# Twelve transformer layers on one core: the norm's pieces and the AV copy moved in VectorE's order, the context contraction cut into 128 + 64 rows

## The chip, the cores and the metric

One core of a Trainium2 chip runs the whole forward pass in one launch. The metric is the device time of that launch in microseconds, the median of several runs. Engines: TensorE (PE in the profile; its weight loads are PEld), VectorE (DVE), ScalarE (ACT), GpSimd (POOL) and SyncE (SP), which issues the transfers.

## The reference

A decoder of four blocks on x of 8 x 256 tokens x 256 features, with a context of 8 x 256 x 192. Each block adds self-attention, cross-attention on the context, and a feed-forward part, each on the normalised x:

```python
x = x + _L0_attn_ref(_layernorm(x), Wq, bq, Wk, bk, Wv, bv, Wo, bo)
x = x + _L0_xattn_ref(_layernorm(x), ctx_768, ...)   # k = ctx @ Wk, v = ctx @ Wv: 192 contracted
x = x + _L0_ffn_ref(_layernorm(x), ...)
...
def _L2_xattn_ref(x, context, Wq, Wk, Wv, Wo, bo):    # 16 heads of 64
    q, k, v = split(x @ Wq), split(context @ Wk), split(context @ Wv)
    attn = softmax(einsum('bhid,bhjd->bhij', q, k) * SCALE)
    return merge(einsum('bhij,bhjd->bhid', attn, v)) @ Wo + bo
```

All arithmetic is float32. Attention layers by number: 0 (16 heads of 16, window mask), 1 (context, 8 heads of 32), 3, 4 (context, 16 of 64), 5, 6 (16 of 16), 7 (context, 16 of 64), 9 (16 of 64, causal), 10 (context, 8 of 64). Layers 2, 8 and 11 are a mixer and two expert layers.

## The kernel before

The attention layers 0, 1, 4, 6, 7, 9 and 10 run in `chain` (line 433), in four chains: [0, 1], [4], [6, 7], [9, 10]. Every layer is four **units**, one for each pair of sequences (512 tokens), 28 units in all. A unit has G slots for each of its two sequences, 2G in all (`NS`; G is 8, but 4 in layers 1 and 10), with two heads to a slot. The slots of a chain are numbered g without a break, and each engine walks through them in an order written out by hand; semaphores join them.

**TensorE in slot g** (lines 636 to 737): a lump of projections if the slot has one; the scores of slot g (line 675, two heads of `dh` rows in different row ranges, into PSUM banks 2(g%2) and 2(g%2)+1); the product of probabilities and V of slot g - 3 (line 701, "AV", bank 6); the transposes of the probabilities of slot g - 2 (line 713, banks 4 and 5); in output slots the product with Wo (line 726, bank 7); in the last two slots of a unit the transposes of the next unit's h (line 630, bank 7). Masked layers also multiply a mask in (line 667).

**VectorE in slot g** (lines 795 to 835): the copy of the AV product of slot g - 4 into OT, if a chunk of 128 features ends there (line 801; in every slot where two heads fill 128 partitions); its share of the copies of the lump; the row maxima of the scores (line 812), with the reciprocals of the row sums of slot g - 1 between the two (line 816); the copy of the first transposed probabilities, PT (line 822); in output slots the addition to X (line 827); in slots g1 - 8 to g1 - 3 of a unit, one of six **norm pieces** for the next unit (`norm_piece`, line 352): 0 and 1 take statistics (line 318), 2 and 3 work out the inverse root in small steps, each waiting for the one before, 4 and 5 apply it (line 335) into h. In slot g0 - 2 half of hT is copied (line 509). ScalarE takes the exponentials (line 584), the second PT copy (line 593), its copies of the lump and the other half of hT (line 513). GpSimd multiplies with the reciprocals (line 550).

**Lumps.** Slot g0 of a unit starts with the Q and K groups, slot g0 + 3 with the V groups. A group is one PSUM bank of 128 x up to 512, over two matmuls (`KD` = 2): for Q and non-context K and V 128 rows each of hT, for a context layer 96 rows each of the transposed context cT (`kr`). A float32 matmul is recorded as two instructions. Q and K alternate, q0 k0 q1 k1 and so on; Q is copied by VectorE, K by ScalarE, V by the two in turn (all by VectorE where it has a bias). Groups go round three banks (`group_bank`), so group n waits for the copy of group n - 3 (`wait_copied`), and the scores after a lump wait for the last but two and last but one. The layers with 16 heads of 64 have 8 Q, 8 K and 8 V groups, layer 10 has 4 of each, the others 2, 2 and 4. Layers 0 and 6 are **wide**: VectorE copies each Q group twice, and each V group in two parts.

SyncE loads the context of the next unit once all projections of the present one are done (line 522).

Of the kernel before, what the change touches and what calls it, by code (L numbers as in the profile page):

```python
# [13 lines left out]
P = 128  # L14
B, S, D = 8, 256, 256
# [16 lines left out]
class Attn:  # L32


    def __init__(self, name, heads, dh, scale, ctx=False, mask=None, kv_heads=None, qkv_bias=False,
# [25 lines left out]
        for key, n in (("wq", KD * (2 * D if normed else nq)), ("wk", 0 if normed else KD * nq),  # L61
                       ("wv", KD * self.NV), ("wo", self.NC * D),
                       ("bq", self.nch if qkv_bias and not normed else 0),
                       ("bk", self.nch if qkv_bias and not normed else 0),
                       ("bqk", 2 * D if normed else 0), ("bv", self.NV if qkv_bias else 0),
                       ("bo", D if out_bias else 0), ("lnw", KD if normed else 0),
                       ("lnb", KD if normed else 0), ("wg", D if selected else 0)):
            self.at[key] = (at, n)
            at += n
# [324 lines left out]
class Unit:  # L394


    def __init__(self, layer, pair, index, g0, n0, v0, a0, c0):
# [12 lines left out]
        self.tiles = [(kt, qt) for kt in range(2) for qt in range(2) if not (self.masked and kt > qt)]  # L410

# [21 lines left out]
def chain(k, layers):  # L433
# [81 lines left out]
    with nc.Block() as block:  # L515
        @block.sync
        def _(sp):
            for u in units:
                if u.L.ctx:
                    if u.index:  # L520
                        sp.wait_ge(k.prod_ready, u.n0)
                    sp.dma_start(k.cT[0:CR, :, :], k.dram["ctxT"][u.pair]).then_inc(k.ctx_in, 16)
# [31 lines left out]
        def _(act):  # L554
            def evacuate(u, n):
# [3 lines left out]
                act.wait_ge(k.prod_ready, u.n0 + n + 1)  # L559
# [39 lines left out]
        def _(pe):  # L599
            seven = None  # L600

            def group(u, n):
                kind, c, engine = u.groups[n]
                L, A, kr = u.L, u.L.at, u.L.kr
                out = k.ps[:, group_bank(u, n), :]
                kv_in = k.cT if L.ctx else k.hT
                for m in range(KD):
# [4 lines left out]
                    elif kind == "k":  # L612
                        w = k.w(u.layer, "wk", A, kr).rearrange("p (c n) -> p c n", c=KD)
                        i = nc.tensor.matmul(out, w[:, m, c * P:(c + 1) * P], kv_in[0:kr, m, :],  # L614
                                             start=m == 0, stop=m == KD - 1)
                    else:
                        t, c0 = c
                        nv = min(BANK, L.NV)
                        w = k.w(u.layer, "wv", A, kr).rearrange("p (c n) -> p c n", c=KD)
                        i = nc.tensor.matmul(out[:, 0:nv], kv_in[0:kr, m, t * P:(t + 1) * P], w[:, m, c0:c0 + nv],  # L620
                                             start=m == 0, stop=m == KD - 1)
                i.then_inc(k.prod_ready, 1)

# [12 lines left out]
            for g in range(SLOTS):  # L636
# [8 lines left out]
                for m, n in enumerate(groups):  # L645
# [6 lines left out]
                    group(u, n)  # L652
# [87 lines left out]
        def _(dve):  # L740
            def evacuate(u, n):
# [3 lines left out]
                dve.wait_ge(k.prod_ready, u.n0 + n + 1)  # L745
# [1377 lines left out]
def _pack_attn(L, a):  # L2123
# [13 lines left out]
    else:  # L2137
# [5 lines left out]
        if L.out_bias:  # L2143
            bo = a[n + "bo"]
    parts = [_rows(wq), _rows(_copies(wk, L), L.kr),
             _rows(wv, L.kr), _rows(wo)]
# [8 lines left out]

def _layout(a):

    out = {"x": a["x"].reshape(NPAIR, TT, P, D).transpose(2, 0, 1, 3),
           "ctxT": a["ctx_768"].reshape(NPAIR, 2 * S, KD, CR).transpose(0, 3, 2, 1)}
# [25 lines left out]
```

## Time and profile before

| | us |
|---|---|
| median of 3 runs (3682.74 to 3683.53) | 3683.01 |
| the profiled execution | 3683.24 |
| its span, first to last instruction | 3681.5 |
| TensorE busy | 3166.7 (86%) |
| VectorE busy | 1782.1 (48%) |
| ScalarE busy | 1327.5 (36%) |
| GpSimd busy | 917.8 (25%) |

Busy time is the time in which at least one instruction of an engine ran. Matmuls are pipelined: the recorded time of one reaches beyond the start of the next, so the pace of a stretch is read from starts, not from durations. A row of the timeline merges a run of instructions of one line; "xN" is their number. "[0.26 <-DVE work L801]" means that the engine was idle for 0.26 us and what released it. The waits list gives the total, the number and the longest of such idle times.

### The profile page before, as it was taken

What the parts mean: (1) busy time and instruction counts of PE and PEld (TensorE: products, weight loads), DVE (VectorE), ACT (ScalarE), POOL (GpSimd) and SP (SyncE); (2) the same over time, 40 slices, a digit from 0 to 9 for tenths busy, and PEclk for the clock granted to TensorE, in tenths of its full rate; (3) what the DMA queues carried; (4) which work ended last, traced back from release to release, by engine and by line L of the source; (5) the groups of instructions that cost most, each with busy time, mean ns of one, the idle gap of its engine ahead of it and who ended that gap; (6) DMA issues with size and microseconds to landing.
All of it is one profiled execution on the core that took longest, in us unless ns stands there. A gap on an engine that the chain in (4) does not pass through costs nothing. (4 is left out here: it accounts for less than half of the span.)

```text
span 3681.5 us, 46318 instructions
## 1 busy us (share of the span) xinstructions
PE 3166.7 (86%) x16268; PEld 1950.5 (53%) x16268; DVE 1782.1 (48%) x4590; ACT 1327.5 (36%) x4388; POOL 917.8 (25%) x775
## 2 busy tenths in 40 slices
PE   8999858878899997879999999899999998962994
PEld 4555545555455564446655555564455555541662
DVE  5666674444445454546755444336444455451002
ACT  4555423333334442326654444300333444310110
POOL 3444300000223231114433222200222233223003
PEclk9999978888999996569999999999999999976997
DMA  1000010000000000010000000220000000041112
GB/s 49 1 5 18 22 44 3 0 0 0 22 5 1 5 1 15 0 47 1 1 5 28 5 5 1 107 100 0 25 1 1 1 5 11 5 183 48 58 57 80
DMA packets 18688, 89.05 MB, mean 24 GB/s; under 512 B 2286, under 2 KB 10701, under 8 KB 15040
## 3 DMA queue, kind: packets, MB, share of 16 engines
q1 hardware_dynamic: 15424, 79.03, 5.6%
q0 software_dynamic: 3072, 7.50, 0.7%
q8 instruction: 114, 1.87, 0.2%
q14 instruction: 78, 0.64, 0.1%
HBM read 72.74 MB, written 14.68 MB: 24 GB/s over the span
## 5 line engine op out<-in xcount | busy, mean ns | idle before, releaser
L550 POOL TENSOR_TENSOR Pb<-Pb,rs 128x256 f32<-128x256 f32 (+1 forms) x343 | 462.6, 1359 | 1029.1 <-DVE rs L816 1028.6
L812 DVE TENSOR_REDUCE nm<-ps 128x2 f32<-128x512 f32 x768 | 516.4, 673 | 193.2 <-PE ps L675 190.4
L584 ACT ACTIVATE Pb<-ps,nm 128x256 f32<-128x256 f32 (+1 forms) x1028 | 458.7, 454 | 369.9 <-DVE nm L812 366.6
L701 PE MATMUL ps<-PT,work 128*64 128x256 f32 (+3 forms) x3072 | 388.6, 372 | 77.3 <-DVE work L801 75.1
L675 PE MATMUL ps<-work 64*128 64x256 f32 (+3 forms) x3072 | 411.3, 384 | 3.7 <-ACT Pb L584 3.7
L550 POOL TENSOR_TENSOR work<-work,rs 128x1024 f32<-128x1024 f32 (+2 forms) x169 | 228.8, 1364 | 461.4 <-DVE rs L816 461.3
L701 PEld LDWEIGHTS ps<-PT,work 128*64 128x64 f32 (+1 forms) x3072 | 177.5, 125 | 272.7 <-DVE work L801 152.8
L675 PEld LDWEIGHTS ps<-work 64*128 64x128 f32 (+1 forms) x3072 | 249.4, 185 | 136.2 <-issue 104.4
L610 PE MATMUL ps<-hT,arena 128*128 128x512 f32 x544 | 265.8, 611 | 42.8 <-ACT hT L513 36.3
L822 DVE COPY PT<-ps 128x512 f32<-128x512 f32 (+1 forms) x384 | 248.1, 646 | 96.2 <-PE ps L713 95.9
L584 ACT ACTIVATE work<-ps,nm 128x256 f32<-128x256 f32 (+1 forms) x508 | 226.9, 454 | 167.2 <-DVE nm L812 165.9
L713 PE MATMUL ps<-ident,Pb 128*128 128x128 f32 x1884 | 263.9, 282 | 3.0 <-POOL Pb L550 3.0
L593 ACT ACTIVATE PT<-ps 128x512 f32<-128x512 f32 (+1 forms) x384 | 215.7, 562 | 102.6 <-PE ps L713 101.9
L713 PEld LDWEIGHTS ps<-ident,Pb 128*128 128x128 f32 x1884 | 202.8, 142 | 86.6 <-issue 81.6
L726 PE MATMUL ps<-arena,work 128*128 128x256 f32 x1088 | 244.4, 379 | 2.5 <-DVE work L801 2.5
L753 DVE TENSOR_SCALAR work<-ps 128x512 f32<-128x512 f32 x112 | 77.4, 691 | 324.5 <-PE ps L610 324.5
L726 PEld LDWEIGHTS ps<-arena,work 128*128 128x128 f32 x1088 | 202.3, 190 | 29.4 <-issue 4.2
L584 ACT ACTIVATION_READ_ACCUMULATOR Pb<-ps,nm 128x1 f32 x1028 | 207.1, 201 | 0.0
L610 PEld LDWEIGHTS ps<-hT,arena 128*128 128x128 f32 x544 | 103.3, 194 | 169.7 <-issue 165.5
L563 ACT ACTIVATE work<-ps 128x512 f32<-128x512 f32 x112 | 66.9, 597 | 340.8 <-PE ps L614 340.8
L614 PE MATMUL ps<-cT,arena 96*128 96x512 f32 x352 | 167.5, 598 | 0.6 <-DMA cT<-ctxT 0.6
L620 PE MATMUL ps<-arena,cT 96*128 96x512 f32 (+1 forms) x384 | 154.6, 558 | 0.1
(291 smaller groups left out, 4263.6 us busy)
## 6 DMA issues: line engine op xcount, KB each, us to landing
work<-moe SPq DMA_DIRECT2D x10, 2048.0 KB, 26.8
arena<-moe SPq DMA_DIRECT2D x6, 2048.0 KB, 13.3
arena<-w SPq DMA_DIRECT2D x2, 4224.0 KB, 13.1
cT<-ctxT SPq DMA_DIRECT2D x16, 384.0 KB, 3.4
arena<-w SPq DMA_DIRECT2D x1, 4096.0 KB, 13.6
xb<-work SPq DMA_DIRECT2D x2, 2048.0 KB, 9.1
Pb<-xb SPq DMA_DIRECT2D x8, 512.0 KB, 4.7
arena<-w SPq DMA_DIRECT2D x2, 1282.0 KB, 5.4
```

Of the source, the lines that this page charges most:

```text
L550: i = nc.gpsimd.tensor_tensor(x, x, inv.unsqueeze(3).to_broadcast(list(x.shape)), ALU.mult)
L584: nc.scalar.activation(P_of(g)[:, m, 0:keys], k.ps[:, 2 * (g % 2) + j, q * S:q * S + keys], ACT.Exp, bias=k.nm[:, g % 16, m:m + 1], accum_ ...
L593: nc.scalar.activation(x.seen(k.PT[:, g % 2, 1, :]), x.seen(k.ps[:, 5, :]), ACT.Copy).then_inc(k.pT_copied_a, 1)
L610: i = nc.tensor.matmul(out, w[:, m, c * P:(c + 1) * P], k.hT[:, m, :], start=m == 0, stop=m == KD - 1)
L614: i = nc.tensor.matmul(out, w[:, m, c * P:(c + 1) * P], kv_in[0:kr, m, :], start=m == 0, stop=m == KD - 1)
L620: i = nc.tensor.matmul(out[:, 0:nv], kv_in[0:kr, m, t * P:(t + 1) * P], w[:, m, c0:c0 + nv], start=m == 0, stop=m == KD - 1)
L675: i = nc.tensor.matmul(k.ps[:, 2 * (g % 2) + j, q * S:q * S + keys], QT[r, 2 * c + b if L.wide else c, a * S + q * P:a * S + (q + 1) * P], ...
L701: i = nc.tensor.matmul(k.ps[r0:r0 + (L.VW if L.wide else L.dh), 6, q0:S], v, k.PT[:, (g - 3) % 2, j, kt * S:(kt + 1) * S - q0], start=star ...
L713: i = nc.tensor.transpose(k.ps[:, 4 + j, o:o + P], P_of(g - 2)[:, 2 * j + qt, kt * P:(kt + 1) * P], k.ident[:])
L726: i = nc.tensor.matmul(k.ps[:, 7, q * D:(q + 1) * D], OT(x)[:, c, o:o + P], wo[:, c, :], start=c == 0, stop=c == L.NC - 1)
L812: nc.vector.tensor_reduce(k.nm[:, g % 16, 2 * j:2 * j + 2], src, AX.X, ALU.max, negate=True).then_inc(k.negmax_ready, 1)
L822: nc.vector.tensor_copy(x.seen(k.PT[:, g % 2, 0, :]), x.seen(k.ps[:, 4, :])).then_inc(k.pT_copied_v, 1)
```

## The change

Three things inside `chain`, and the layout of the context and its weights:

- VectorE's norm pieces 0 to 3 for the next unit stand between its copies in the lumps of the present one (`ahead`); pieces 4 and 5 come together at the end of slot g0 + 4 (in layer 9, which adds h itself, g0 + G + 4).
- The AV copy of slot g - 3 stands in slot g, after the row maxima and before the PT copy, instead of at the head of slot g + 1.
- In context layers two K or V groups are made together (`group_pair`): each one's first 128 rows in a full matmul, then the last 64 rows of the one from partitions 0 to 63 and of the other from 64 to 127, where the context and the weights have a second copy. The copies of both wait for both (`ready`). The order in all chained layers is q0 q1 k0 k1 q2 q3 and so on; V goes through the tokens first.

```diff
-        for c in range(L.nch):
-            qk += [("q", c, "v"), ("k", c, "a")]
-        vv = [(t, c) for t in range(TT) for c in range(0, L.NV, BANK)]
+        for c in range(0, L.nch, 2):
+            qk += [("q", c, "v"), ("q", c + 1, "v"), ("k", c, "a"), ("k", c + 1, "a")]
+        vv = [(t, c) for c in range(0, L.NV, BANK) for t in range(TT)]
...
+    def paired(self, n):
+        return self.L.ctx and self.groups[n][0] != "q"
+    def ready(self, n):
+        return self.n0 + (n // 2 * 2 + 2 if self.paired(n) else n + 1)
...
-                    sp.dma_start(k.cT[0:CR, :, :], k.dram["ctxT"][u.pair]).then_inc(k.ctx_in, 16)
+                    sp.dma_start(k.cT[:], k.dram["ctxT"][u.pair]).then_inc(k.ctx_in, 16)
...
-                act.wait_ge(k.prod_ready, u.n0 + n + 1)
+                act.wait_ge(k.prod_ready, u.ready(n))
...
+            def group_pair(u, n):
+                kind, c, engine = u.groups[n]
+                L, A = u.L, u.L.at
+                out = [k.ps[:, group_bank(u, n + b), :] for b in range(2)]
+                half = [slice(64 * b, 64 * b + 64) for b in range(2)]
+                if kind == "k":
+                    w = k.w(u.layer, "wk", A)
+                    at = L.nch * P + c // 2 * P
+                    for b in range(2):
+                        nc.tensor.matmul(out[b], w[:, (c + b) * P:(c + b + 1) * P], k.cT[:, 0, :], start=True, stop=False)
+                    for b in range(2):
+                        nc.tensor.matmul(out[b], w[half[b], at:at + P], k.cT[half[b], 1, :],
+                                         start=False, stop=True).then_inc(k.prod_ready, 1)
+                else:
...
+                    for b in range(2):
+                        nc.tensor.matmul(out[b][:, 0:nv], k.cT[:, 0, (t + b) * P:(t + b + 1) * P], w[:, 0, c0:c0 + nv],
+                                         start=True, stop=False)
+                    for b in range(2):
+                        nc.tensor.matmul(out[b][:, 0:nv], k.cT[half[b], 1, (t + b) * P:(t + b + 1) * P],
+                                         w[half[b], 1, c0:c0 + nv], start=False, stop=True).then_inc(k.prod_ready, 1)
...
                     if m >= 3:
                         wait_copied(u, n - 3)
                     elif group_bank(u, n) == 7:
                         pe.wait_ge(*seven)
-                    group(u, n)
+                    if not u.paired(n):
+                        group(u, n)
+                    elif n % 2:
+                        group_pair(u, n - 1)
...
+            def ahead(u, n):
+                if u.L.nch >= 4:
+                    return {0: (0,), 2: (1,), 4: (2,), 6: (3,)}.get(n, ())
+                return {1: (0, 1), 2: (2,), u.QK: (3,)}.get(n, ())
...
             for g in range(SLOTS):
-                if 0 <= g - 4 < LAST:
-                    x, s = step[g - 4], g - 4 - step[g - 4].g0
-                    if x.ends(s):
-                        a, c = divmod(s // x.L.CS, x.L.NC)
-                        dve.wait_ge(k.av_ready, g - 3)
-                        nc.vector.tensor_copy(OT(x)[:, c, a * S:(a + 1) * S], k.ps[:, 6, 0:S]).then_inc(k.av_normed, 1)
                 u, groups = lump(g)
...
                 for n in groups:
                     if u.groups[n][2] == "v":
                         evacuate(u, n)
+                    for part in ahead(u, n):
+                        norm_part(u, part)
...
+                if 0 <= g - 3 < LAST:
+                    x, s = step[g - 3], g - 3 - step[g - 3].g0
+                    if x.ends(s):
+                        a, c = divmod(s // x.L.CS, x.L.NC)
+                        dve.wait_ge(k.av_ready, g - 2)
+                        nc.vector.tensor_copy(OT(x)[:, c, a * S:(a + 1) * S], k.ps[:, 6, 0:S]).then_inc(k.av_normed, 1)
                 if 0 <= g - 2 < LAST:
...
-                if g < LAST:
-                    part = g - step[g].g1 + 8
-                    if 0 <= part < 6:
-                        norm_part(step[g], part)
+                if g < LAST and g == step[g].g0 + (step[g].L.G + 4 if step[g].L.res_h else 4):
+                    norm_part(step[g], 4)
+                    norm_part(step[g], 5)
```

On the host, the context is stored as its first 128 features and a doubled copy of the last 64 (512 KB for a unit instead of 384), the value weights likewise, and the key weights as 128 rows and, for two chunks together, 64 + 64 rows.

## Rows read from the trace of the kernel before

**Rows 1.** Busy time by stage, 1912 to 2367 us: layer 7, with its columns.

```profile
core 0: us, PE busy (x) PEld busy (x) DVE busy (x) ACT busy (x) POOL busy (x), PEclk, DMA share, GB/s
...
1912.00:2367.00 455.00, 432.39 (x2248) 259.20 (x2248) 212.01 (x479) 193.55 (x630) 133.02 (x73) 1.00 0.03 8
```

**Rows 2.** Waits, whole span: who waited for whom, total us, times, longest.

```profile
PE ps L701 <- DVE work L801: 75.1, 112, 1.3
...
PE ps L610 <- ACT hT L513: 36.3, 24, 1.7
```

**Rows 3.** TensorE's waits in the tails of chains, 436:449, 1376:1390 and 3251:3263.

```profile
PE ps L701 <- DVE work L801: 1.2, 1, 1.2
...
PE ps L701 <- DVE work L801: 1.4, 2, 0.7
...
PE ps L701 <- DVE work L801: 1.9, 2, 1.2
```

**Rows 4.** Timeline of a plain slot of layer 4: start, us, engine, line, operation.

```profile
1002.61 1.14 PE L675 MATMUL ps<-work 64*128 64x256 f32 x8
...
1002.89 0.41 DVE L801 COPY work<-ps 128x256 f32<-128x256 f32 x1
...
1003.68 1.09 PE L701 MATMUL ps<-PT,work 128*64 128x256 f32 x8
...
1004.47 0.66 DVE L812 TENSOR_REDUCE nm<-ps 128x2 f32<-128x512 f32 x1
...
1005.40 0.69 DVE L822 COPY PT<-ps 128x512 f32<-128x512 f32 x1 [0.27 <-PE ps L713]
1005.73 0.49 PE L675 MATMUL ps<-work 64*128 64x256 f32 x2
```

**Rows 5.** Timeline of TensorE, only what starts between 1002.60 and 1002.63.

```profile
1002.61 0.49 PE L675 MATMUL ps<-work 64*128 64x256 f32 x2
```

**Rows 6.** Timeline of layer 4, a slot behind norm piece 2.

```profile
1124.81 0.37 DVE L375 BATCH_NORM_AGGREGATE mv<-st 128x2 f32<-128x6 f32 x4
...
1126.22 0.16 DVE L366 SCALAR_TENSOR_TENSOR rstd<-rt,rstd 128x4 f32<-128x4 f32 x1
...
1126.77 1.09 PE L701 MATMUL ps<-PT,work 128*64 128x256 f32 x8 [1.10 <-DVE work L801]
```

**Rows 7.** Timeline of layer 4, behind an output product.

```profile
1139.71 1.14 PE L675 MATMUL ps<-work 64*128 64x256 f32 x8
1139.89 0.69 DVE L827 TENSOR_TENSOR X<-ps,res 128x512 f32<-128x512 f32 x1 [6.72 <-PE ps L726]
1140.50 0.72 DVE L335 TENSOR_SCALAR h<-X,mv,rstd 128x256 f32<-128x256 f32 x2
```

**Rows 8.** Timeline of layer 4, end of a Q/K lump.

```profile
964.40 1.88 PE L614 MATMUL ps<-cT,arena 96*128 96x512 f32 x4
...
964.60 0.69 DVE L753 TENSOR_SCALAR work<-ps 128x512 f32<-128x512 f32 x1 [2.75 <-PE ps L610]
...
966.22 1.56 PE L675 MATMUL ps<-work 64*128 64x256 f32 x11
```

**Rows 9.** Timeline of layer 4, a V lump to the next scores.

```profile
1078.04 13.90 PE L620 MATMUL ps<-arena,cT 96*128 96x512 f32 x32
...
1079.95 0.69 DVE L776 COPY work<-ps 128x512 f32<-128x512 f32 x1 [1.14 <-PE ps L620]
1081.67 0.60 ACT L567 ACTIVATE work<-ps 128x512 f32<-128x512 f32 x1 [1.93 <-PE ps L620]
...
1091.86 1.14 PE L675 MATMUL ps<-work 64*128 64x256 f32 x8
```

**Rows 10.** Timeline of TensorE in layer 0, behind a V lump.

```profile
161.27 0.59 PE L667 MATMUL ps<-mask_window,identb 128*128 128x512 bf16 x2 [0.18 <-DVE work L768]
```

**Rows 11.** Timeline of TensorE in layer 1, the V lump.

```profile
326.90 3.80 PE L620 MATMUL ps<-arena,cT 96*128 96x256 f32 x16
```

**Rows 12.** Timeline of TensorE, the first groups of chain [4].

```profile
933.39 3.75 PE L610 MATMUL ps<-hT,arena 128*128 128x512 f32 x4 [0.73 <-ACT hT L513]
937.70 3.78 PE L614 MATMUL ps<-cT,arena 96*128 96x512 f32 x4 [0.55 <-DMA cT<-ctxT]
```

More of the change, by code:

```diff
@@ L60, in __init__ @@
         nq = self.nch * P
-        for key, n in (("wq", KD * (2 * D if normed else nq)), ("wk", 0 if normed else KD * nq),
+        for key, n in (("wq", KD * (2 * D if normed else nq)),
+                       ("wk", 0 if normed else nq + nq // 2 if ctx else KD * nq),
                        ("wv", KD * self.NV), ("wo", self.NC * D),
@@ L603, in group @@
                 kind, c, engine = u.groups[n]
-                L, A, kr = u.L, u.L.at, u.L.kr
+                L, A = u.L, u.L.at
                 out = k.ps[:, group_bank(u, n), :]
-                kv_in = k.cT if L.ctx else k.hT
                 for m in range(KD):
@@ L612, in group @@
                     elif kind == "k":
-                        w = k.w(u.layer, "wk", A, kr).rearrange("p (c n) -> p c n", c=KD)
-                        i = nc.tensor.matmul(out, w[:, m, c * P:(c + 1) * P], kv_in[0:kr, m, :],
+                        w = k.w(u.layer, "wk", A).rearrange("p (c n) -> p c n", c=KD)
+                        i = nc.tensor.matmul(out, w[:, m, c * P:(c + 1) * P], k.hT[:, m, :],
                                              start=m == 0, stop=m == KD - 1)
@@ L618, in group @@
                         nv = min(BANK, L.NV)
-                        w = k.w(u.layer, "wv", A, kr).rearrange("p (c n) -> p c n", c=KD)
-                        i = nc.tensor.matmul(out[:, 0:nv], kv_in[0:kr, m, t * P:(t + 1) * P], w[:, m, c0:c0 + nv],
+                        w = k.w(u.layer, "wv", A).rearrange("p (c n) -> p c n", c=KD)
+                        i = nc.tensor.matmul(out[:, 0:nv], k.hT[:, m, t * P:(t + 1) * P], w[:, m, c0:c0 + nv],
                                              start=m == 0, stop=m == KD - 1)
                 i.then_inc(k.prod_ready, 1)
+            def group_pair(u, n):
+                kind, c, engine = u.groups[n]
+                L, A = u.L, u.L.at
+                out = [k.ps[:, group_bank(u, n + b), :] for b in range(2)]
[9 more added lines that the diff above has]
+                else:
+                    t, c0 = c
+                    nv = min(BANK, L.NV)
+                    w = k.w(u.layer, "wv", A).rearrange("p (c n) -> p c n", c=KD)
+                    for b in range(2):
[4 more added lines that the diff above has]
+                                         w[half[b], 1, c0:c0 + nv], start=False, stop=True).then_inc(k.prod_ready, 1)
             def wait_copied(u, n):
@@ L744, in evacuate @@
                 src = k.ps[:, group_bank(u, n), :]
-                dve.wait_ge(k.prod_ready, u.n0 + n + 1)
+                dve.wait_ge(k.prod_ready, u.ready(n))
                 if kind == "q" and L.wide:
@@ L2144, in _pack_attn @@
             bo = a[n + "bo"]
-    parts = [_rows(wq), _rows(_copies(wk, L), L.kr),
-             _rows(wv, L.kr), _rows(wo)]
+    wk = _copies(wk, L)
+    parts = [_rows(wq), _context_keys(wk) if L.ctx else _rows(wk), _context_values(wv) if L.ctx else _rows(wv), _rows(wo)]
     if L.qkv_bias:
@@ L2153, in _pack_attn, with _context, _context_keys, _context_values @@
     return np.concatenate(parts, axis=1)
+def _context(c):
+    c = c.reshape(NPAIR, 2 * S, DC).transpose(0, 2, 1)
+    return np.stack([c[:, 0:P], np.concatenate([c[:, P:], c[:, P:]], axis=1)], axis=2)
+def _context_keys(w):
+    low = w[P:].reshape(DC - P, -1, 2, P)
+    return np.concatenate([w[0:P], low.transpose(2, 0, 1, 3).reshape(P, -1)], axis=1)
+def _context_values(w):
+    return np.concatenate([w[0:P], np.concatenate([w[P:], w[P:]], axis=0)], axis=1)
 def _layout(a):
     out = {"x": a["x"].reshape(NPAIR, TT, P, D).transpose(2, 0, 1, 3),
-           "ctxT": a["ctx_768"].reshape(NPAIR, 2 * S, KD, CR).transpose(0, 3, 2, 1)}
+           "ctxT": _context(a["ctx_768"])}
     for n, L in ATTN.items():
```

## The prediction

> **What bounds the kernel now.** I read the busy time by stage first, then the waits of TensorE, then single slots in time order. In the chained attention layers TensorE sets the pace: 432 of 455 us in layer 7 at a clock of 1.00, with VectorE at 212 [rows 1]. So TensorE time counts one for one there, and everything else counts only where TensorE waits for it. A plain slot of layer 4 shows the same: scores at 1002.61, next scores at 1005.73, a slot of 3.12 us with TensorE never idle [rows 4]. Two kinds of wait remain. One is at the seam between units, for the ScalarE half of the hT copy: 36.3 us in 24 waits [rows 2]; it comes after the exponentials of the last slot, which the change leaves alone, so I keep it. The other is the AV product's wait for the copy of the AV product before it (line 801): 75.1 us in 112 waits [rows 2]. The reason is in the order of VectorE: that copy stands at the head of a slot, behind a norm piece that stands at the tail of the one before. In [rows 6] the ten small operations of piece 2 run from 1124.81 to 1126.38, and only then comes the copy for which TensorE idles 1.10 us.
>
> **Norm pieces and AV copy.** The tails of the chains have such waits with no norm piece near, 1.2 + 1.4 + 1.9 us [rows 3] and once more 1.4 for the second chain of the same form, 5.9 us in 7 waits; they are a latency from product to copy to product and stay. That leaves 69.2 us in 105 waits. A wait is counted from the modelled end of the matmul before, while back to back the next one starts 0.07 us ahead of that end (1.14 us of scores from 1002.61, next start 1003.68 [rows 4]), so each costs 0.07 more: 69.2 + 7.4 = **76.6 us** that can go.
>
> Does the AV copy's new place cost anything? In the plain slot the AV product starts at 1003.68, and eight instructions take 1.02 to stream; its result is there by about 1004.9. VectorE is in its second reduce until about 1005.07 (0.66 from 1004.47, less the overlap) and today copies PT at 1005.40 [rows 4]. An AV copy occupies about 0.33, so in its new place it fills 1005.07 to 1005.40, and PT goes at 1005.40 as before. PT must be there for the AV product of the next slot at 1005.73 + 1.07 = 1006.80; it would be done at 1006.15, a margin of 0.65 us. I cost this move at nothing; the cover is that margin.
>
> Where do the pieces go? Pieces 0 to 3 go into the lumps. In a lump with nch of 4 or more VectorE copies a Q group in 0.69 us after 2.75 us of idling [rows 8], so a piece (two statistics some 0.7; ten small operations 1.57, of which four aggregates 0.37 and six at 0.2 [rows 6]; piece 3, six at 0.2 = 1.2) fits, and no Q copy is late for its bank: cost nothing. Exception: the two wide layers, 0 and 6, where piece 3 stands behind the first V copy. In layer 0 the V groups are 64 columns wide, and TensorE already waits for the V copies there (0.18 [rows 10]), so piece 3 is paid in full: +1.2 x 4 = 4.8. In layer 6 the groups are four times as wide and hide all but about 0.1: +0.4.
>
> Pieces 4 and 5 now run together, four applies at 0.32, 1.3 us in all, mostly behind the X addition of an output slot. By [rows 7]: scores start 1139.71, X addition 1139.89, applies 1140.50 to 1141.80, then the reduces (1.27), AV copy (0.33) and PT copy, ready for TensorE about 1144.15. The slot itself no longer has a wait for the copy, so the next AV product would come at 1139.71 + 3.12 + 1.07 = 1143.9: a wait of 0.3. It applies to layers 4, 7, 10 (12 units, 3.6); the wide layer 6 and layer 1 about 0.2 (1.6), the masked layers 0 and 9 about 0.1 (0.8). Sum +6.0, with bounds 0 and 0.83 a unit (today's cost of the slot with one piece), 0 to +23.
>
> **Context contraction.** Before, a K or V group of a context layer is two matmuls of 96 rows, each recorded as two instructions: 32 instructions of 512 columns take 13.8 us, 0.43 each, 1.72 a group [rows 9]. After, two groups take four full instructions (1.72) and four half ones. Do the 64-row halves run side by side? The scores are exactly such pairs: two instructions of 64 x 256 start within the same 0.03 us [rows 5], and eight take 1.07 [rows 4]; one after another, at 0.43 per 512 columns, they would take 1.7. So I take the halves at 0.87 for all four, against 1.72. From a full matmul to a 64-row one TensorE loses 0.1 idle (last group starts 964.40, +1.72 = 966.12, scores 966.22 [rows 8]) and another 0.1 because the first weights are not loaded ahead, 0.19 together. A pair costs 1.72 + 0.19 + 0.87 = 2.78, against 3.44.
>
> The Trainium skill, "TensorEngine Tiling (Array Packing)", Key Properties, says that changing the tiling mode drains the TensorE. That speaks against this change, which adds some 120 changes of mode; the row agrees and gives 0.1. If a change cost the whole modelled tail of a matmul (1.88 recorded against 1.72 of pace), 0.16, the sum would be some 8 us worse.
>
> But a pair brings a new wait. `ready` lets the copy of either group start only when both are done, and three banks go round: before pair p TensorE waits for the copy of the first group of pair p - 1. In the Q/K lump two Q groups (3.44 us) stand between pairs and hide it. In the V lump nothing does: start of copy 0.20 after the group's end, 0.69 of copy, 0.05 back = 0.94 (the copy starts at 1079.95 where the group ended at 1079.75 [rows 9]), plus 0.1 of weights not loaded ahead. The end of each lump waits for the last pair's first copy likewise: 0.94 (VectorE) or 0.85 (ScalarE, 0.60 of copy [rows 9]) where today it is 0.1. Queued behind this wait on TensorE are the scores of the slot, and behind these all engines.
> Per unit of layers 4 and 7: Q/K lump 4 x (2.78 + 0.19 - 3.44) - 0.19 + 0.76 = -1.3; V lump 4 x 2.78 + 3 x 1.04 + 0.94 = 15.2 against 13.82 (1078.04 to the scores at 1091.86 [rows 9]), +1.3. Sum **0.0**, x 8.
> Layer 10, with half as many: -0.4 and +0.6, +0.2 x 4 = 0.8.
> Layer 1: one K pair, +0.2; two V pairs of 256 columns, whose 16 instructions take 3.7 today [rows 11]: 2 x 1.56 + 0.76 + 0.66 = 4.5 (a copy of 256 columns is 0.41 [rows 4]), +0.8. Sum +1.0 x 4 = 4.0.
> So the row tiles, which save 0.66 a pair on TensorE, bring nothing: the saving is spent on copies no longer hidden. Total +5 (with 0.1 more or less per pair, 92 pairs: -4 to +14).
> K now comes after two Q groups, so the first context wait of the chain [4], 0.55 us [rows 12], goes: -0.6. Context transfers grow from 96 to 128 partitions, but they are issued a whole unit ahead; nothing.
>
> **Sum.** -76.6 + 5.2 (wide layers) + 6.0 + 4.8 - 0.6 = -61.2 us. The profiled execution took 3683.24 us (span 3681.5), the median of the runs 3683.01; so 3683.0 - 61.2 = **3622 us**. By the bounds: 3622 - 6 - 9 = 3607 to 3622 + 17 + 9 = 3648.
>
> **Rivals.**
> 1. Slower: the halves run one after the other. With 512 columns in flight for each half, or because each half ends an accumulation begun in 128-row mode, the overlap of the scores need not hold. Price: 0.86 x 84 pairs + 0.46 x 8 = 76 us, so 3698. It turns the sign when about 80% of the overlap is lost (61 of 76), and shows as slower by over 0.2% from about 90%. Against it: [rows 5]. Chance 0.07, with a further 0.03 for a partial loss that ends within 0.2%.
> 2. VectorE becomes the bound of the slot: the AV copy now waits for a product of its own slot, and PT waits behind it. It decides once PT is more than 0.65 us late. The price I take is 0.1 us in each of the 224 slots of layers 4, 7, 9 and 10, which copy in every slot: 22 us, 3644. For it: two engines now hand over within one slot. Against: by the plain slot PT keeps its time. Chance 0.12.
> 3. The clock falls in the V lumps, where TensorE now idles 0.9 us of every 3.8. At half clock the first four instructions of a chain took 3.75 us [rows 12] in place of 1.72; 2 us in each of 16 context units is 32 us, 3654. Against: the seams idle 36.3 / 24 = 1.5 us each [rows 2] and the clock stays 1.00 [rows 1]. Chance 0.03.
> 4. The new waits are shorter than I think, or the seams shrink too. Without any wait for copies (4.8 us a unit in layers 4 and 7, 2.7 in 10, 2.3 in 1, 58 us in all) it would be about 3565. The code of `ready` speaks against it. Chance 0.03 for anything under 3604.
>
> **How the numbers follow.** My forecast has 0.72 and covers 3607 to 3638; rival 2 and the upper bounds reach 3648. The range 3604 to 3648 leaves out rivals 1, 3 and 4 and part of 2, under 0.2. A difference of 0.2% (7 us) is about what a measurement of this kernel can tell from no change. Faster: forecast, rivals 2 to 4, 0.90; within 0.2%: 0.03; slower: 0.07.
>
> **What would show it.** In the trace of after: TensorE's wait for the AV copy falls from 75.1 us to under 12 (6 in the tails), with the plain slot still 3.12; the slot after the merged applies has one wait of about 0.3 for PT. Pairs of half matmuls start within some 15 ns of each other, and a K pair takes 2.8 us. The V lump of layers 4 and 7 lasts about 15.2 us to the next scores instead of 13.82, with three waits of about 0.8 to 0.9 for V copies, alternating with matmuls; layer 0's V lump is 1.2 longer. A unit of layer 7 is some 4 us shorter. I am wrong if the V lumps are shorter than today, if a K pair takes 3.6, or if the plain slot grows.

## The result, and the profile after

| | before | after |
|---|---|---|
| median, us | 3683.27 (4 runs, 3682.74 to 3686.17) | 3618.01 (4 runs, 3615.21 to 3620.33) |
| profiled execution, us | 3683.24 | 3620.33 |
| its span, us | 3681.5 | 3618.6 |

The ratio is 0.9821, with a 95% interval of 0.9804 to 0.9838: 65 us faster. The forecast was 3622, its range 3604 to 3648.

The waits of TensorE, whole span, columns as in [rows 2] (line numbers are those of the changed kernel: the AV product is line 737, the Wo product 762, the first matmuls of Q groups 618, of V pairs 651, the scores 711; the copies of AV and PT are lines 860 and 866, those of V 812 and 809 on VectorE and 576 on ScalarE):

```profile
PE ps L618 <- ACT hT L522: 36.2, 24, 1.7
PE ps L651 <- DVE work L812: 24.4, 28, 0.9
...
PE ps L711 <- issue: 11.9, 15, 0.9
...
PE ps L711 <- ACT work L576: 10.4, 12, 0.9
...
PE ps L737 <- DVE PT L866: 6.8, 21, 0.4
...
PE ps L703 <- DVE work L804: 3.6, 3, 1.2
...
PE ps L762 <- DVE work L860: 2.4, 4, 0.6
PE ps L711 <- DVE work L809: 2.4, 4, 0.6
...
PE ps L651 <- DVE work L809: 2.2, 4, 0.6
```

The 75.1 us in 112 waits of [rows 2] are not in the list any more: the AV product waits for the AV copy nowhere. 6.8 us of waits for PT stand in their place. The seam's 36.2 us are untouched. New are the waits that the pairs bring: 28 of 0.87 us for V copies inside the V lumps, 3 in each of eight units and 1 in each of four (24.4 us), one of 0.6 in each unit of layer 1 (2.2 us), and one in front of the scores at each of the 32 lump ends of the context layers (11.9 + 10.4 + 2.4 us in the rows, and one more of 0.8). Together these are 52 us, two thirds of what the AV copy had cost.

The changed timeline of a unit of layer 4, TensorE alone: the first round of the Q/K lump (lines 642 and 644 are the full and the half K matmuls), then the V lump and the scores behind it, to set against [rows 8] and [rows 9].

```profile
1034.39 3.67 PE L618 MATMUL ps<-hT,arena 128*128 128x512 f32 x8 [1.74 <-ACT hT L522]
...
1037.90 1.88 PE L642 MATMUL ps<-cT,arena 128*128 128x512 f32 x4
...
1039.71 1.13 PE L644 MATMUL ps<-cT,arena 64*128 64x512 f32 x4
1040.77 3.70 PE L618 MATMUL ps<-hT,arena 128*128 128x512 f32 x8
...
1070.09 1.88 PE L651 MATMUL ps<-arena,cT 128*128 128x512 f32 x4
...
1071.90 1.13 PE L654 MATMUL ps<-arena,cT 64*128 64x512 f32 x4
...
1073.85 1.98 PE L651 MATMUL ps<-arena,cT 128*128 128x512 f32 x4 [0.82 <-DVE work L812]
...
1075.76 1.13 PE L654 MATMUL ps<-arena,cT 64*128 64x512 f32 x4
...
1077.80 1.95 PE L651 MATMUL ps<-arena,cT 128*128 128x512 f32 x4 [0.91 <-DVE work L812]
...
1085.61 0.71 PE L711 MATMUL ps<-work 64*128 64x256 f32 x4 [0.87 <-ACT work L576]
```

A K pair takes 1040.77 - 1037.90 = 2.87 us where two K groups took 3.44. In the V lump the pairs are 3.93 us apart (1073.85 to 1077.80), a wait in each; from 1070.09 to the scores at 1085.61 it lasts 15.5 us, 1.7 more than in [rows 9].

### The profile page after: what moved, and what is told of

Its sections match the earlier page's. It is cut to its first block and busy times, and to the rows that moved or that the text cites. A ratio compares the mean times of both kernels' runs of the same rounds, so it can differ in the third digit from the quotient of the medians.

```text
span 3618.6 us, 46382 instructions
## 1 busy us (share of the span) xinstructions
PE 3120.2 (86%) x16268; PEld 1911.7 (53%) x16268; DVE 1755.9 (49%) x4590; ACT 1317.0 (36%) x4388; POOL 915.8 (25%) x775
## 5 line engine op out<-in xcount | busy, mean ns | idle before, releaser
L711 PE MATMUL ps<-work 64*128 64x256 f32 (+3 forms) x3072 | 412.9, 385 | 29.2 <-issue 11.9
L618 PE MATMUL ps<-hT,arena 128*128 128x512 f32 x544 | 258.1, 619 | 42.8 <-ACT hT L522 36.2
L866 DVE COPY PT<-ps 128x512 f32<-128x512 f32 (+1 forms) x384 | 246.7, 642 | 20.2 <-PE ps L749 20.1
L1019 PE MATMUL ps<-work 128*128 128x256 f32 x512 | 136.4, 414 | 17.6 <-DVE work L1480 17.6
L871 DVE TENSOR_TENSOR X<-ps,res 128x512 f32<-128x512 f32 x56 | 38.7, 691 | 226.5 <-PE ps L762 226.5
## 6 DMA issues: line engine op xcount, KB each, us to landing
arena<-moe SPq DMA_DIRECT2D x6, 2048.0 KB, 13.5
```

The costliest lines, as they stand in the source:

```text
L618: i = nc.tensor.matmul(out, w[:, m, c * P:(c + 1) * P], k.hT[:, m, :], start=m == 0, stop=m == KD - 1)
L711: i = nc.tensor.matmul(k.ps[:, 2 * (g % 2) + j, q * S:q * S + keys], QT[r, 2 * c + b if L.wide else c, a * S + q * P:a * S + (q + 1) * P], ...
L866: nc.vector.tensor_copy(x.seen(k.PT[:, g % 2, 0, :]), x.seen(k.ps[:, 4, :])).then_inc(k.pT_copied_v, 1)
L1019: i = nc.tensor.matmul(k.ps[:, 2 * (s % 2) + j, kt * S:(kt + 1) * S], KT[:, h // L.per, o:o + P], k.QT[:, h, a * S:(a + 1) * S], start=Tru ...
```

## The experiments

All were built from the kernel before or from the changed one; each was timed in turns with the kernel before on the same chip. The first four rows share one chip, the next four another and the last three a third, so a difference of a few microseconds between rows of different groups is less sure than one within a group. A diff shows what differs from the kernel named.

| run | median, us | ratio to before | 95% interval | chained layers | of these layer 0 | rest |
|---|---|---|---|---|---|---|
| before (trace) | | | | 2284.5 | 253.0 | 1397.0 |
| changed (trace) | | | | 2224.8 | 256.6 | 1393.8 |
| norm and AV moved, no pairs | 3609.61 | 0.9796 | 0.9782 to 0.9809 | 2216.6 | 257.4 | 1391.8 |
| pairs only | 3686.08 | 1.0007 | 0.9998 to 1.0016 | 2292.1 | 251.2 | 1391.1 |
| norm moved only | 3647.27 | 0.9898 | 0.9883 to 0.9913 | 2248.7 | 257.0 | 1397.3 |
| AV copy moved only | 3605.80 | 0.9791 | 0.9776 to 0.9806 | 2205.9 | 247.8 | 1397.0 |
| changed, both halves in the same rows | 3698.66 | 1.0047 | 1.0032 to 1.0062 | 2303.3 | 258.7 | 1389.2 |
| changed, piece 3 elsewhere in three layers | 3614.60 | 0.9817 | 0.9803 to 0.9830 | 2216.7 | 248.5 | 1394.7 |
| changed, first full matmul ahead of the wait | 3594.69 | 0.9757 | 0.9744 to 0.9770 | 2200.6 | 258.8 | 1396.0 |
| for speed: AV, pairs, first ahead, lump order | 3568.17 | 0.9692 | 0.9679 to 0.9705 | 2169.5 | 246.7 | 1396.6 |
| changed, again | 3619.87 | 0.9822 | 0.9809 to 0.9836 | 2224.6 | 256.8 | 1394.9 |
| AV copy and pairs, norm in its old slots | 3610.30 | 0.9795 | 0.9782 to 0.9809 | 2214.3 | 248.0 | 1395.5 |
| the same, first full matmul ahead | 3582.74 | 0.9725 | 0.9712 to 0.9739 | 2186.4 | 246.6 | 1394.5 |

The last three columns are read from each kernel's one trace, in us: the sum of the four chains, from the first Q matmul of a chain to the end of its last product with Wo, layer 0 in it, and all the rest of the span. No edit touches the code of that rest, yet it takes from 1389.2 to 1397.3 us. Most of this is in two stretches: the one between layers 4 and 6 took from 250.0 to 254.6 us, at a granted clock of 0.61 in the shortest and 0.59 in the longest, and the one between layers 7 and 9 from 220.4 to 225.4. So differences of a few microseconds between kernels are better read from the chained layers than from the medians.

### The parts alone

**Norm pieces and AV copy moved, no pairs.** From the kernel before: `ahead`, the place of pieces 4 and 5, the AV copy's place and the group order of the change; contraction 96 + 96 as before.

> The kernel before with the norm pieces and the AV copy in their new places, in the new group order, and no pairs: each context group contracts 96 + 96 rows as before. My theory (the gain is all in VectorE's order, the pairs give nothing): 3683.3 - 76.6 + 5.2 + 6.0 = 3618 us or a little less, TensorE's wait for the AV copy gone but for the tails; V lump of layer 7 still 13.8 us. Rival A (the pairs carry a real part of the gain, 92 pairs by 0.66 = 60 us, and the waits for the AV copy were mostly slack that comes back as other waits): 3660 or more. Rival B (the clock falls in layer 0 because of piece 3 in its V lump): the fall is here too, layer 0 about 5 to 6 us longer than its work.

Measured: 3609.6. VectorE's order carries all of the gain and more, and the changed kernel, at 3618.0, is 8 us behind it (8.2 in the chained layers). Rival A falls. Rival B is borne out: the clock falls in layer 0 here too, in the second and the fourth unit, which take 66.9 and 63.8 us where the third takes 62.1.

**Pairs alone.** From the changed kernel:

```diff
-                    for part in ahead(u, n):
-                        norm_part(u, part)
...
+                if 0 <= g - 4 < LAST:
...
+                    part = g - step[g].g1 + 8
+                    if 0 <= part < 6:
+                        norm_part(step[g], part)
```

> The kernel before with the context contraction in 128 + 64 rows and pairs alone; norm pieces and AV copy stay in their old places. My theory: the 0.66 us that each pair saves is spent on copies no longer hidden, 3683.3 + 5 = 3688, between 3679 and 3697; V lump of layers 4 and 7 some 15 us to the next scores, TensorE waiting there some 0.9 us for each V copy. Rival A (the pairs carry a real part of the gain): 3683.3 - 40 to - 60, so 3625 to 3645.

Measured: 3686.1, +3 us, within 0.2% of before. The chained layers take 7.6 us more; the rest of the trace was 5.9 us shorter and hides most of it. Its waits, in the columns of [rows 2]:

```profile
PE ps L737 <- DVE work L837: 75.2, 112, 1.3
...
PE ps L651 <- DVE work L812: 24.4, 28, 0.9
```

The waits for the AV copy are all still there (75.2 us for 75.1), and the 28 waits for V copies have come on top.

**Norm pieces alone.** From the kernel before, `ahead`, the place of pieces 4 and 5 and the group order.

> Only the norm pieces moved (in the new group order); the AV copy stays at the head of the next slot. My theory: pieces 0 to 3 leave the slots, but the two applies, now in one slot, stand before an AV copy, 0.83 + 0.65 = 1.5 us of wait in most units, and the X addition's small wait stays: 3683.3 - 69 - 7.4 + 28 x 1.5 + 5 = 3650, between 3640 and 3660. Rival C (the place of the AV copy is all that matters): hardly faster than 3675.

Measured: 3647.3. The wait for the AV copy (here line 807) halves:

```profile
PE ps L701 <- DVE work L807: 34.8, 30, 1.4
```

Waits of up to 1.4 us, about one a unit, are the merged applies in front of the AV copy, with the tails beside them.

**AV copy alone.** From the kernel before:

```diff
-                if 0 <= g - 4 < LAST:
-                    x, s = step[g - 4], g - 4 - step[g - 4].g0
...
+                if 0 <= g - 3 < LAST:
+                    x, s = step[g - 3], g - 3 - step[g - 3].g0
...
                 if 0 <= g - 2 < LAST:
                     x = step[g - 2]
```

> Only the AV copy moved into the slot of its product; the norm pieces stay one to a slot. My theory: the copy no longer stands behind a piece; a piece now delays the row maxima of the next slot, and with them PT, which has 0.65 us of margin. Pieces 0, 1, 4, 5 (0.65 each) fit, pieces 2 and 3 (1.57 and 1.2) leave about 0.3 to 0.8 us of wait for PT in two slots of a unit: 3683.3 - 76.6 + 28 x 0.8 = 3629, between 3618 and 3645. Rival D (the norm pieces are the whole cost wherever the copy stands): above 3665.

Measured: 3605.8, 77 us faster than before and the fastest of the four (78.6 us less in the chained layers). I had expected 3629, because pieces 2 and 3 would make PT late. The timeline of layer 4 in this kernel, with piece 2 (lines 375 to 366) in its old slot; lines 806, 816 and 822 are the row maxima, the AV copy and the PT copy:

```profile
1213.95 1.14 PE L675 MATMUL ps<-work 64*128 64x256 f32 x8
...
1214.24 0.37 DVE L375 BATCH_NORM_AGGREGATE mv<-st 128x2 f32<-128x6 f32 x4
...
1215.03 1.09 PE L701 MATMUL ps<-PT,work 128*64 128x256 f32 x8
...
1215.65 0.17 DVE L366 SCALAR_TENSOR_TENSOR rstd<-rt,rstd 128x4 f32<-128x4 f32 x1
1215.73 0.68 DVE L806 TENSOR_REDUCE nm<-ps 128x2 f32<-128x512 f32 x1
...
1216.99 0.41 DVE L816 COPY work<-ps 128x256 f32<-128x256 f32 x1
...
1217.32 0.68 DVE L822 COPY PT<-ps 128x512 f32<-128x512 f32 x1
...
1218.15 1.09 PE L701 MATMUL ps<-PT,work 128*64 128x256 f32 x8
```

The row maxima start 0.6 us late (1215.73 for a plain 1215.12, 1.17 after the scores at 1213.95), the PT copy at 1217.32 instead of 1216.74, and it ends at 1218.00. The AV product starts at 1218.15 without a wait, 3.12 after the last one. Two cushions take up the longest piece. VectorE was idle before the row maxima of a plain slot, 0.47 us in the kernel before (the row below, the maxima of [rows 4]'s slot) and 0.80 here, as in the slot whose maxima start at 1205.77, because the AV copy is no longer in that place:

```profile
1003.78 0.69 DVE L812 TENSOR_REDUCE nm<-ps 128x2 f32<-128x512 f32 x1 [0.47 <-PE ps L675]
```

Piece 2 takes 1.49 us from its start to the maxima's (1214.24 to 1215.73). The idle time takes up all but 0.6 of it, and those 0.6 fit into the margin of 0.65 that PT has, with less than 0.1 left. I had counted the idle time in the case of the applies and not here. So with the AV copy ahead of them the pieces cost next to nothing in the slots: outside the tails of the chains TensorE waits for PT six times in this trace, by 0.2 us each, all in layers 1 and 10, and not in layer 4.

### The row tiles

**Both halves through the same rows.** From the changed kernel:

```diff
-                half = [slice(64 * b, 64 * b + 64) for b in range(2)]
+                half = [slice(0, 64) for b in range(2)]
```

> The changed kernel with both 64-row halves of a pair from partitions 0 to 63, so that both go through the same rows of the array. (The odd K groups then take the even one's last 64 weight rows: the odd key chunks of the context layers are not what they should be; all instructions and sizes are the same.) Theory of the row tiles: the halves run side by side in the changed kernel and one after the other here, 0.86 us more in 84 pairs and 0.46 in 8, 3618 + 76 = 3694 us. Rival: they do not overlap in the changed kernel either, or the overlap is worth little: 3618 to 3635.

Measured: 3698.7, 81 us above the changed kernel, which was timed on another chip; the chained layers of the two traces differ by 78.5 us. The K pair of a unit of layer 4, to be read against the 1.13 us of line 644 above:

```profile
1052.73 1.88 PE L642 MATMUL ps<-cT,arena 128*128 128x512 f32 x4
1054.54 1.98 PE L644 MATMUL ps<-cT,arena 64*128 64x512 f32 x4
1056.45 3.70 PE L618 MATMUL ps<-hT,arena 128*128 128x512 f32 x8
```

The same four instructions in one row range take 0.85 us more, in different ranges they run side by side. This is rival 1 of the prediction carried out, and its price, forecast as 76 us, is about right. Without the overlap the change as a whole would have been slower than before by 0.47%.

**First full matmul ahead of the wait.** From the changed kernel: a pair's first full matmul needs only a bank that is long free, so it is issued before `wait_copied(u, n - 3)`; `group_pair` then issues only the 64-row halves.

```diff
                 for m, n in enumerate(groups):
+                    if u.paired(n) and n % 2:
+                        group_half(u, n - 1, 0)
                     if m >= 3:
                         wait_copied(u, n - 3)
...
                     elif n % 2:
+                        group_half(u, n - 1, 1)
                         group_pair(u, n - 1)
```

> The changed kernel, with the first full matmul of a pair issued before the wait for the copy of the previous pair's first group, whose bank only the second group of the pair needs. Theory (a pair's saving is spent on that wait): 28 waits in the V lumps of 0.87 us, 0.86 of each hidden, and 0.1 of weight load: 3618 - 26 = 3592, V lump of layer 7 about 12.5 us instead of 15. Rival (the V lump is held by the copies' own pace): 3612 or more.

Measured: 3594.7, 23 us under the changed kernel (24.2 in the chained layers). The V lump of a unit of layer 4 (line 644 the full, 664 the half matmuls, 724 the scores):

```profile
1069.00 1.88 PE L644 MATMUL ps<-arena,cT 128*128 128x512 f32 x4
1070.82 1.13 PE L664 MATMUL ps<-arena,cT 64*128 64x512 f32 x4
1071.88 2.01 PE L644 MATMUL ps<-arena,cT 128*128 128x512 f32 x4
...
1079.83 1.13 PE L664 MATMUL ps<-arena,cT 64*128 64x512 f32 x4
1081.82 1.14 PE L724 MATMUL ps<-work 64*128 64x256 f32 x8 [0.87 <-ACT work L576]
```

12.8 us to the scores instead of 15.5, and 1.0 us less than before the change. The wait between pairs is gone; the one at the end stands. So the V lump was not held by the pace of the copies but by where TensorE waited for them.

### Piece 3 and the clock in layer 0

TensorE in layer 0 of the changed kernel, behind the V lump (line 628 the V matmuls, 703 the mask, 711 the scores), which answers to [rows 10]:

```profile
94.68 1.90 PE L628 MATMUL ps<-arena,hT 128*128 128x64 f32 x16
97.77 0.59 PE L703 MATMUL ps<-mask_window,identb 128*128 128x512 bf16 x2 [1.19 <-DVE work L804]
98.29 1.66 PE L711 MATMUL ps<-work 32*128 32x128 f32 x8
```

The wait is 1.19 instead of 0.18: piece 3, as forecast. From the first V matmul to the scores the lump takes 3.61 us where it took 2.60. But the eight score instructions behind it last 1.66 us, where a plain slot of this layer shows 0.93. Busy time and clock of this layer's four units, columns as in [rows 1]:

```profile
15.00:79.10 64.10, 60.91 (x396) 36.49 (x397) 42.67 (x107) 34.99 (x146) 25.37 (x31) 0.92 0.02 7
79.10:146.00 66.90, 64.17 (x441) 38.92 (x441) 42.05 (x107) 35.77 (x147) 28.17 (x34) 0.92 0.01 1
146.00:208.00 62.00, 59.34 (x440) 36.14 (x440) 41.89 (x107) 35.57 (x147) 28.20 (x34) 1.00 0.00 1
208.00:271.70 63.70, 60.97 (x440) 37.03 (x440) 42.64 (x108) 35.72 (x147) 28.18 (x34) 0.97 0.03 10
```

The granted clock falls to its lower level, 1.2 GHz, in the second and the fourth unit and not in the third, with the same instructions in all three. Measured from the first Q matmul of one unit to that of the next (the windows above are rounded), the three take 66.8, 62.1 and 63.7 us: 4.7 and 1.6 over the third. Those are 6.3 us that no term of my sum had.

**Piece 3 in slot g0 + 1.** From the changed kernel, for layers 0, 1 and 6:

```diff
-                return {1: (0, 1), 2: (2,), u.QK: (3,)}.get(n, ())
+                return {1: (0, 1), 2: (2,)}.get(n, ())
...
+                if g < LAST and g == step[g].g0 + 1 and step[g].L.nch < 4:
+                    norm_part(step[g], 3)
```

> The changed kernel, but in the layers with two Q groups (0, 1 and 6) norm piece 3 stands at the end of slot g0 + 1 instead of behind the first V copy. Theory: the 1.2 us of TensorE idling in layer 0's V lump goes (4 x 1.2), and with it the two falls of the clock there (at 98 and 228 us, 13.6 us at half clock, some 6 us lost): 3618 - 11 = 3607. Rival (the falls of the clock have another cause and stay): 3613.

Measured: 3614.6, with a ratio of 0.9817 against 0.9821 and 0.9822 of the changed kernel: the totals can't tell them apart, and neither theory's number is confirmed by them. The trace can: the four units of layer 0 take 248.5 us instead of 256.6, the waits at the mask (line 703) fall from 3.6 to 0.5 us, and the clock falls only in the first unit, as before the change. All other chained layers take the same time in both traces, 1968.2 us. So the place of piece 3 alone is worth 8.1 us in layer 0, where 11 were expected.

**The changed kernel again.**

> The changed kernel once more, as it is, beside the next two on the same chip, since a few microseconds are in question and its runs spread over 5 us. Expected 3618, between 3613 and 3622. Theory (piece 3 in layer 0's V lump lets the clock fall): its trace has half-clock stretches in layer 0 behind V lumps, but not always the same ones.

Measured: 3619.9. The clock fell in the same two units:

```profile
79.50:146.00 66.50, 63.48 (x433) 38.70 (x440) 42.06 (x107) 35.72 (x147) 28.21 (x34) 0.92 0.01 1
146.00:208.00 62.00, 58.87 (x433) 36.25 (x440) 41.90 (x107) 35.49 (x148) 28.20 (x34) 1.00 0.00 1
208.00:272.00 64.00, 60.44 (x433) 37.05 (x440) 42.66 (x108) 35.97 (x148) 28.21 (x34) 0.97 0.03 10
```

My second guess, that the places would vary, fell for this pair of traces; in the trace of the kernel with the first full matmul ahead they were the second and the third unit.

**AV copy and pairs, norm pieces in their old slots.** From the changed kernel, without `ahead`, with one piece a slot as before.

> The changed kernel with the norm pieces back in their old slots: AV copy and pairs alone. Theory (once the AV copy has moved, the pieces cost nothing in the slots, and their new place costs a little in layer 0): 3606 + 3 to 8 for the pairs = 3611, some 7 us under the changed kernel. Rival (the pieces' new place is worth something beside the pairs): 3618 or more.

Measured: 3610.3 beside 3619.9, 9.6 us less. The second and the fourth unit of its layer 0, which is all at full clock but for the first unit:

```profile
79.50:141.00 61.50, 58.98 (x434) 36.37 (x442) 42.70 (x107) 35.68 (x148) 28.27 (x34) 1.00 0.00 1
...
202.00:263.50 61.50, 59.26 (x434) 36.43 (x442) 43.34 (x108) 35.59 (x147) 28.27 (x34) 1.00 0.03 10
```

Layer 0 takes 248.0 us here and 256.8 in the changed kernel: 8.8 us, most of the 9.6. The chained layers together differ by 10.3.

### A faster version

**Split first: AV copy, pairs, first full matmul ahead.** The kernel of the last experiment with `group_half`, TensorE's order in the lump slots as in the change.

> As the last version for speed (AV copy moved, pieces in their slots, first full matmul ahead of the wait), but TensorE's order in the lump slots as in the changed kernel. It parts the gain of that version: theory, 28 waits x 0.95 = 26 us from the early matmul, so 3585, and 16 units x 2 lump ends of some 0.5 to 0.9 us from the order, the remaining 17 to 20 us. Rival (nearly all comes from the early matmul): 3570.

Measured: 3582.7, 27.6 us under the 3610.3 on the same chip (27.9 in the chained layers); forecast 26.

**With the lump order changed too.** In context layers, while the last pair of a lump is copied, TensorE does the AV product (Q/K lump) or the transposes (V lump), then the scores; `lump_copied` holds the waits for the last copies.

```diff
+                late = groups and u.L.ctx
+                if late and g in starts:
+                    av_of(g)
+                elif late:
+                    transposes_of(g)
+                if groups:
+                    lump_copied()
+                scores_of(g)
+                if not (late and g in starts):
+                    av_of(g)
+                if not late or g in starts:
+                    transposes_of(g)
```

> A version for speed: the AV copy in its product's slot, the norm pieces back in their old slots, pairs with the first full matmul ahead of the wait, and in the lump slots of context layers TensorE does the AV product (Q/K lump) or the transposes (V lump) before the scores, so that they run while the last pair is copied. Theory: 3606 (AV copy alone) - 8 x 3.7 (layers 4 and 7) - 4 x 1.8 (10) - 4 x 0.7 (1) - 0.6 = 3566 us. Rival (the reordering shifts the same wait to the later exponentials): 3580 or more.

Measured: 3568.2 (3567.8 to 3570.3), the fastest of all, 3.1% under the kernel before and 50 us under the changed one. The end of a Q/K lump of layer 4 (657 half K matmuls, 755 AV, 727 scores, 769 transposes):

```profile
1041.31 1.13 PE L657 MATMUL ps<-cT,arena 64*128 64x512 f32 x4
1042.37 1.09 PE L755 MATMUL ps<-PT,work 128*64 128x256 f32 x8
1043.39 1.14 PE L727 MATMUL ps<-work 64*128 64x256 f32 x8
...
1046.98 1.09 PE L755 MATMUL ps<-PT,work 128*64 128x256 f32 x8 [0.35 <-DVE PT L891]
```

The wait behind the lump is gone; of its 0.8 us, a wait of 0.35 for PT comes back in the slot after, since the scores started later. Against the trace of the kernel without the new lump order all 32 waits at lump ends are gone, 25.5 us, and the waits for PT grew from 6.4 us in 17 to 13.0 in 34. The chained layers take 16.9 us less, at the lower end of the 17 to 20 expected. The medians, taken on two chips, differ by 14.6; 2.1 us of that gap is code that the edit does not touch, which was longer in this trace.

## Why the prediction was right, and where it was not

The time, 3618, lies 4 us from the forecast of 3622, and the mechanism was right for the AV copy's wait, for the pairs that run side by side and for the copies that spend their saving. Several terms of the sum were off and nearly cancelled; that part is luck. By the prediction's own steps:

- **TensorE is the bound, so its waits count one for one:** right. The plain slot stayed at 3.12 us, and the AV copy alone, with 69 us of waits fewer (75.1 gone, PT's from 0.7 to 6.6), took 78.6 us off the chained layers. The prediction's 0.07 us of lost overlap for each of the 112 waits brings this to 77.
- **76.6 us of waits for the AV copy can go, the tails stay:** right in size: the AV copy alone brought 77 us. In the tails the wait changed its name, from the AV copy to PT, and became shorter: 6.6 us in 9 waits before, 4.2 in 10 after.
- **"The reason is in the order of VectorE":** right, but the prediction gave the 76.6 us to two edits together, and one was enough. The AV copy's place is the whole of it; the norm pieces' new place alone brings 36 us, and on top of the AV copy it costs: 9.6 us with pairs (3619.9 against 3610.3) and about 4 without (3609.6 against 3605.8). In the chained layers it is 10.3 and 10.7 us, the same in both; the 4 came out small because the rest of the one trace was 5.2 us shorter. The step that lacked was to ask of each edit what it does if the other is there. The plain slot's rows would have told: a late row maximum has 0.8 us of VectorE's idle time (0.47, and 0.33 of the AV copy that leaves) and then 0.65 of PT's margin, about the 1.49 of the longest piece.
- **AV copy in its new place costs nothing:** shown by 3605.8; rival 2 falls.
- **Merged applies, 0.3 in layers 4, 7 and 10:** right there: the traces show one wait per unit in a slot behind them, 0.24 of idle and 0.07 of lost overlap, in 11 of the 12 units. The rows show the four applies, 1.37 us behind the X addition, and the wait:

```profile
1099.53 1.37 DVE L336 TENSOR_SCALAR h<-X,mv,rstd 128x256 f32<-128x256 f32 x4
...
1103.24 1.09 PE L737 MATMUL ps<-PT,work 128*64 128x256 f32 x8 [0.24 <-DVE PT L866]
```

  In layers 0, 1, 6 and 9, for which the prediction added 2.4 us, no such wait stands in the list.

- **Piece 3 in layer 0, 1.2 us a unit:** right as a wait (1.19 for 0.18), wrong as a cost: I let only this term stand and had the clock fall in the V lumps of context layers, as rival 3. It stayed at 1.00 there and fell in layer 0, 6.3 us in the trace.
- **A pair is 2.78 us:** measured 2.87 for a K pair with the way back, and a round of the Q/K lump 6.38 (1034.39 to 1040.77) and 6.41 from the second on, where 3.44 + 2.78 + 0.19 = 6.41 was forecast. The Q/K lump of layers 4 and 7 became 1.2 us shorter, forecast 1.3.
- **The V lump's waits:** there as forecast, but a pair with its wait is 3.93 and not 3.82, so the lump grew by 1.7 and not by 1.3. That is some 3 us over eight units.
- **The pairs bring nothing, +4.8 us:** measured +3 alone, +8 on the norm and AV kernel, +4.5 on the AV copy (3610.3 against 3605.8, which were not timed side by side). In the chained layers of the traces the three agree: +7.6, +8.2 and +8.4. So they cost some 8 us, 4 more than the sum had with its -0.6 for the first context wait. By unit it is +0.5 in layers 4 and 7 (Q/K lump -1.2, V lump +1.7), forecast 0; +0.4 in layer 10, forecast +0.2; and in layer 1 +0.3 for the Q/K lump and +0.9 for the V lump, forecast +0.2 and +0.8.
- **The drain on a change of mode:** the idle before the half matmuls is 1071.90 - (1070.09 + 1.72) = 0.09, the price in [rows 8]. The 8 us that the prediction set beside the sum for it did not come.

By layer the traces give: layer 0 +3.6, 1 -2.8, 4 -16.0, 6 -4.4, 7 -13.5, 9 -10.7, 10 -15.9, together -59.7 of the 62.9 by which the spans differ. The other 3.2 lie in code that the change doesn't touch; that code took from 1389.2 to 1397.3 us in the thirteen traces, so 3.2 is within its spread. Set against the sum: VectorE's order was forecast at -76.6 + 5.2 + 6.0 = -65.4 and took 67.9 us off the chained layers, although the clock cost 6.3 that the sum had not; the AV copy gave 2 more than forecast, and the norm pieces' new place cost 1 to 2 outside layer 0 where some 6 stood in the sum. The pairs were forecast at +4.2 and cost 8.2. That the forecast of -61.2 and the -59.7 of the chained layers agree so well is the sum of these misses, and part of the -65 of the medians may be that spread.

The first unit of layer 4 gained more than the others: its Q/K lump became 3.7 us shorter (933.39 to 966.22, now 932.64 to 961.76), the other units' 1.2. It starts at the lower clock in both traces, and stayed there for some 5 us in the changed one (until about 938) and for some 9 before (until about 943). In the kernel with the AV copy alone it was some 5 as well, so the pairs are not needed for it; what sets the moment was not tested.

## What to carry to other kernels

When an engine waits for a short copy, ask first what stands before the copy in its own engine's order, and move the copy, not everything that delays it: what is left behind may fit in idle time that nobody waits for. Before a saving in matmuls is believed, find the copy that ran beneath the removed time; here the tiles saved 0.57 us a pair and TensorE then waited 0.87 us for V copies, and one matmul issued ahead of the wait turned that into 23 to 28 us of gain. Two edits that attack the same wait are to be priced one on top of the other.

## What the runs showed of the hardware

Two things I had not expected. The program issues both instructions of the one half and then both of the other, and still the first of each start together, as this window of 0.03 us shows (changed kernel, TensorE, what starts between 1039.70 and 1039.73):

```profile
1039.71 0.70 PE L644 MATMUL ps<-cT,arena 64*128 64x512 f32 x2
```

In all 92 such groups of four (lines 644 and 654) the first two starts are 6 to 8 ns apart, and neither of these two carries the semaphore update that stands on the second instruction of each half; those two start together too, 0.53 us later (0.32 with 256 columns). So the starts don't follow the program's order across row ranges; with both halves in one range they do (without, with, without, with the update, 0.43 to 0.53 us apart), and the four take 1.98 instead of 1.13 us. Whether the engine or the translation of a float32 matmul into two instructions makes that order, the traces don't tell.

And the clock: seams of 1.7 us of idling between full 128 x 512 matmuls left it at 2.4 GHz, while 1.2 us of waiting behind sixteen 64-column V matmuls was followed by 1.2 GHz in some units. All six traced kernels with piece 3 behind the first V copy had such falls in units 2 to 4 of layer 0, and none of the seven without it had; one pair differs in the place of piece 3 alone. What exactly decides between units with the same instructions stays open. Piece 3 is not the only occasion: with the AV copy alone, the first V lump of layer 4 took 16.05 us instead of 13.83, at a granted clock of 0.76 in its stretch 960 to 964.
